# Attention maxima issued further ahead of the rows made from them, in a fused four-layer kernel on eight cores

## What was changed

Pair 2 takes its maximum off by the diagonal and no longer by a row, so four turns are left and the maxima and turns are 68. PACE is raised in pairs 0 to 5, and all of them are issued by the end of pair 5. ScalarE copies a turned row after the first block of the pair before, where it did so after the third. VectorE evacuates the second half of the value rows after the maxima of head 5, where it did so after head 3.

```diff
-ROW_PAIRS = (2, 3, 4, 5, 6)
-DIAG_PAIRS = (0, 1, 7)
+ROW_PAIRS = (3, 4, 5, 6)
+DIAG_PAIRS = (0, 1, 2, 7)
...
-PACE = (21, 29, 38, 47, 56, 65, 69, 69)
-TURN = {(c - 1, 2): c for c in ROW_PAIRS}
+PACE = (22, 32, 42, 51, 60, 68, 68, 68)
+TURN = {(c - 1, 0): c for c in ROW_PAIRS}
...
             diagonals(0, 0)
             diagonals(1, 1)
+            diagonals(2, 2)
             pool.wait_ge(S["wo_hi"], 1)
...
             ffn_low(5)
-            diagonals(7, 2)
+            diagonals(7, 3)
             heads_out(1)
...
                 if hd in (0, 1):
                     low_qk(hd + 2)
-                if hd in (1, 3):
-                    value_rows(hd // 2)
+                if hd in (1, 5):
+                    value_rows(hd // 4)
```

## The program it belongs to

```python
def _attention(x, W_q, W_k, W_v, W_o):          # per core: x is 512 x 256, 16 heads of 16
    q = split(x @ W_q.T)
    k = split(x @ W_k.T)
    v = split(x @ W_v.T)
    attn = jax.nn.softmax(scale * jnp.einsum('bnqd,bnkd->bnqk', q, k), axis=-1)
    o = jnp.einsum('bnqk,bnkd->bnqd', attn, v)
    return o.transpose(0, 2, 1, 3).reshape(b, l, dm) @ W_o.T
```

## The kernel as it stood

| | before |
|---|---|
| time, median of 3 runs | 242.32 us (241.15 to 242.82) |
| the profiled execution, its own time | 243.97 us |
| span of its slowest core (all: 235.1 to 242.2) | 242.2 us |
| TensorE busy | 203.5 us, 84% |
| VectorE busy | 137.4 us, 57% |
| ScalarE busy | 104.3 us, 43% |
| GpSimd busy | 50.4 us, 21% |
| chain that ended last: DMA qpad<-mrow | 5% of the span |

### Its profile

The page is one execution under the profiler, slowest core; times in us unless marked ns, Lnnn a source line. Parts: engine busy times, 40 slices in busy tenths (PEclk is TensorE's granted clock), DMA queues, the critical chain, the costliest instruction groups (busy, mean ns, idle before and its releaser), DMA issues.

```text
span 242.2 us, 3118 instructions; the slowest of 8 cores (235.1 to 242.2 us)
## 1 busy us (share of the span) xinstructions
PE 203.5 (84%) x1160; PEld 125.9 (52%) x1160; DVE 137.4 (57%) x291; ACT 104.3 (43%) x162; POOL 50.4 (21%) x58
## 2 busy tenths in 40 slices
PE   0489799997995798999678959887899799999981
PEld 0487556764431366555323313222247699999951
DVE  0057797647551456987635535661405778778651
ACT  2078513032520344346733335654365576454353
POOL 6000000010216061313099700092140000000000
PEclk9999999999999999999958976997699999999999
DMA  6999999999998596749900000000000000000002
GB/s 130 276 330 336 309 330 337 345 329 257 298 299 311 172 350 224 189 143 132 115 0 1 0 6 0 1 2 0 0 3 0 0 3 0 3 1 1 3 0 87
DMA packets 8456, 32.22 MB, mean 133 GB/s; under 512 B 1296, under 2 KB 2488, under 8 KB 5880
## 3 DMA queue, kind: packets, MB, share of 16 engines
q1 hardware_dynamic: 7688, 31.02, 43.3%
q10 hardware_dynamic: 752, 0.99, 1.5%
HBM read 29.34 MB, written 2.62 MB: 132 GB/s over the span
## 4 chain that ended last, share of the span: by engine, by line
PE 55%; DMA 14%; ACT 11%; DVE 10%; SPq 4%; issue 3%; POOL 1%; POOLq 1%; ACTq 0%; DVEq 0%
PE pair L993 17%; PE pair L1199 7%; DMA up_raw<-in_up_wT 5%; PE pair L1207 5%; PE pair L1221 5%; DMA qpad<-mrow 5%; DMA chunk<-in_gen_w 5%; PE val_ps L993 4%; PE gate_ps L993 4%; SPq L331 3%; PE gen_down_ps L1030 3%; DVE mx L898 2%; ACT pbuf L476 2%; ACT denb L476 2%; PE y_ps L1080 2%
## 5 line engine op out<-in xcount | busy, mean ns | idle before, releaser
L898 DVE TENSOR_REDUCE mx<-pair 128x1 f32<-128x512 f32 x64 | 41.7, 686 | 32.0 <-PE pair L1199 32.0
L476 ACT ACTIVATE pbuf<-pair 128x1024 f32<-128x1024 f32 x32 | 32.6, 1022 | 42.3 <-PE pair L1207 27.9
L1199 PE MATMUL pair<-kring,qpad 128*128 128x512 f32 x64 | 29.7, 509 | 1.8 <-DVE kring L876 0.9
L1199 PEld LDWEIGHTS pair<-kring,qpad 128*128 128x128 f32 x64 | 12.3, 205 | 22.2 <-DVE mx L898 12.1
L1207 PE MATMUL pair<-qpad,kring 49*128 49x512 f32 (+1 forms) x64 | 17.4, 552 | 4.6 <-DMA qpad<-mrow 4.6
L1221 PE MATMUL pair<-pbuf,vaug 128*32 128x512 f32 (+1 forms) x160 | 19.9, 605 | 1.1 <-ACT on L476 1.1
L1009 PE MATMUL pair<-ident_b 128*128 128x512 bf16 x45 | 13.4, 393 | 4.2 <-DMA qpad<-mrow 4.2
L1207 PEld LDWEIGHTS pair<-qpad,kring 49*128 49x128 f32 (+1 forms) x64 | 6.5, 207 | 16.4 <-issue 10.6
L397 POOL TENSOR_TENSOR rows_lo<-xres,rows_hi 128x256 fp32r<-128x256 f32 x3 | 2.4, 807 | 57.0 <-DVE rows_hi L761 57.0
L476 ACT ACTIVATE qT<-qT_ps 128x1024 bf16<-128x1024 bf16 x4 | 4.1, 1024 | 20.3 <-PE qT_ps L1070 20.3
L456 POOL TENSOR_TENSOR diag<-neg_ident,mx 128x512 fp32r<-128x512 f32 x6 | 7.1, 1186 | 25.9 <-DVE mx L898 18.0
(11 more groups left out here) (239 smaller groups left out, 479.6 us busy)
## 6 DMA issues: line engine op xcount, KB each, us to landing
chunk<-in_gen_w SPq DMA_DIRECT2D x16, 1024.0 KB, 15.9
up_raw<-in_up_wT SPq DMA_DIRECT2D x4, 512.0 KB, 11.7
down_raw<-in_down_wT SPq DMA_DIRECT2D x1, 1024.0 KB, 14.2
fgate_raw<-in_gate_wT SPq DMA_DIRECT2D x1, 1024.0 KB, 7.3
fhid_raw<-in_hid_wT SPq DMA_DIRECT2D x1, 1024.0 KB, 9.7
fout_raw<-in_out_wT SPq DMA_DIRECT2D x1, 1024.0 KB, 11.9
k_parts<-k_stage SPq DMA_DIRECT2D x2, 512.0 KB, 2.8
qpad<-q_parts SPq DMA_DIRECT2D x6, 128.0 KB, 4.5
```

The source lines that it names most:

```text
L476: return nc.scalar.activation(out, in_, fn, **kw)
L898: v.tensor_reduce(mx[:, n:n + 1], mx_bank((hd, qt)), AX, ALU.max).then_inc(S["mx"], 1)
L1199: mm(mx_bank((hd, qt)), qpad[:, hd, qt * P:(qt + 1) * P], kring[:, hd // 2, :], start=True, stop=True) \
```

## Expected

TensorE sets the order in the score stage, its longest idle time ended by a row's DMA; -5.6 us (waits, diagonal products), -5 us (clock) and +1.5 us (VectorE) made about -9 us: 233 us, range 227 to 240.

## Measured

Run time went down by 3.2%.

| | before | changed |
|---|---|---|
| time, median of 4 runs each, same chip | 241.99 us (241.15 to 242.82) | 234.92 us (233.2 to 236.83) |
| ratio | | 0.968 (95% interval 0.961 to 0.976) |
| span of the slowest core in the profiled execution (all) | 242.2 us (235.1 to 242.2) | 232.6 us (227.4 to 232.6) |

The kernel became faster by 7.1 us. Ratios and their intervals use undisturbed executions alone, and two kernels further down have no ratio because two of their four executions were disturbed: the one with pair 2 put back by the row (undisturbed: 230.75 and 232.01 us) and the one with the raised pace alone (231.05 and 231.36 us).

What follows compares the result with a forecast made beforehand.

Steps and rivals of the forecast that it cites:

- the row waits of pairs 3 to 6: Score stage, TensorE idle until a pair's row of maxima returns by DMA: 5.4 us before, expected to vanish.
- 1.5 us of wait for pair 2's diagonals: Pair 2, TensorE waiting for GpSimd's diagonals: 1.5 us expected to stay, replacing the row wait of 3.42 us.
- 1.7 us for their products: Pair 2, eight extra matmuls for the diagonals: some 0.43 us a block, 1.7 us added in all.
- the clock term: Score stage, three dips of the granted clock costing up to 2.7 us each: 5 us expected back in all.
- the waits of the forecast: Score stage, TensorE's idle time: -8.8 us for rows, +1.5 us for pair 2's diagonals, +1.5 us for VectorE.
- the term for VectorE: Pairs 1 to 5, maxima crowded there make TensorE wait for VectorE: about 1.5 us given back.
- a way to a slower kernel: Score stage: maxima outrun VectorE, pairs 6 and 7 idle at low clock, about 244 us; slower by over 1%: 0.06.

## Looking back

### Why the prediction was right in direction and 2 us too large

The main cause of the 7.1 us is that the rows of maxima are asked for about half a pair earlier. (A row is a pair's maxima, turned by TensorE, copied by ScalarE and brought back by a DMA, for which TensorE waits ahead of the pair.) Two settings do this together: the raised pace of the products for the maxima, and ScalarE's copies two blocks earlier. The turn for pair 3 now starts 6.4 us ahead of that pair's first score product, where it started 2.9 us ahead. On the slowest core TensorE idled 8.8 us for rows before and 0.0 us after. The kernel before with only these two settings changed took 233.1 us where it took 243.2 us; the changed kernel with only these two put back took 241.5 us against 243.4 us.

- The prediction let the row waits of pairs 3 to 6 vanish. They did, to 0.0 us on every core. The Trainium skill, DMA: Bandwidth & Descriptors, section Rules for kernel authors, says to issue a transfer early, compute, and wait for it late; the trace agrees, 8.8 us against 0.0 us.
- It kept 1.5 us of wait for pair 2's diagonals and 1.7 us for their products. The waits measured 0.35 + 0.50 us. With the row of pair 2 put back that pair took 7.2 us, with the diagonal 10.2 us, so the waits and the products together are 3.0 us, which leaves about 2.1 us for the products. The total is close to the 3.2 us that were forecast because the two errors offset each other.
- What the forecast did not see is that the earlier turn alone would have cured pair 2. It weighed the diagonal against the old wait of 3.42 us; against an early row it costs 2 us over pairs 1 and 2 (18.4 us, where they took 16.4 us with the row put back). The diagonal pays (1.9 us, together with the later value rows) only while the turns are late.
- It gave 1.5 us back for waits of TensorE for VectorE, from maxima crowded into pairs 1 to 5. The idle time for VectorE's maxima rose from 0.8 to 2.4 us, so the size held, but by luck: VectorE was not too slow for them. It stood idle 2.26 us itself until ScalarE had evacuated a group's outputs, with TensorE's banks of maxima full behind it.
- The step that failed is the clock term, 5 us that the forecast took back from three dips of the granted clock in the score stage. Over the eight cores the granted clock in the stage, 95 to 181 us of before and 94 to 170 us after, is 0.908 and 0.941 in the mean. With levels of 1.0 and 0.5 that is 86 x 0.092 x 2 = 15.8 us at half rate before and 76 x 0.059 x 2 = 9.0 us after; the 6.8 us less are worth at most 3.4 us. Most of what is left went into a new dip behind a wait of 2.17 us in pair 4, on every core. With VectorE's spreading of the first group's softmax sums moved one head later that wait shrank to 0.69 us, the dip went, pair 4 fell from 12.4 to 7.8 us, and the kernel took 230.6 us, a ratio of 0.946 where the change alone has 0.968.

TensorE's idle time in the stage fell from 12.04 to 6.65 us in the mean of the cores, 5.4 us less, where the waits of the forecast come to 5.8 us less. So the waits and the products each came out within 0.4 us or so of the forecast, and the clock short by 1.6 us or more: -9 us forecast, -7.1 us measured. The idle time, the clock's 3.4 us at most and the products make up at most 6.7 of the 8.1 us by which the stage became shorter; the rest is not traced to a term. That the forecast lies within 2 us owes something to chance, as the term for VectorE had the right size for another reason and two errors offset each other in pair 2.

The forecast named a way to a slower kernel: waits that only move, and pairs 6 and 7 idling at a low clock once they have no maxima left. The first happened in part, as pair 4 became 2.6 us longer than before; the second did not slow the kernel, as pairs 6 and 7 became 3.1 and 1.3 us shorter.

### What to carry to other kernels

When an in-order engine waits for a transfer that its own earlier work sets off, move that work up before replacing the transfer: here a table of counts, with the copies moved to match, gave 10 us, and replacing one transfer by products cost 2 us on top of it. When one stream is moved ahead, look at each wait that stands in the middle of the streams that serve it: a step placed after head 11 was harmless until the pace reached it before its input was there. Count a wait of TensorE with the slow stretch that may follow it: 1.5 us of wait stood for 4.6 us in the mean of the cores.

### What the runs showed of the hardware

The same wait was followed by very different stretches at half rate. In the changed kernel TensorE idled 2.17 us at the same place on every core, and pair 4 then took from 10.7 us (two cores) to 13.4 us (three cores) in one execution. In the kernel before with only the raised pace and the earlier copies the same wait stood on every core too, and on two of them the granted clock stayed at 1.00 and pair 4 took 9.2 us.

Short waits were not always harmless either. Waits of 0.35 and 0.50 us, 1 us apart in pair 2, left the clock at 1.00 on all eight cores of the changed kernel in one execution. In a second one the same waits were followed by half rate on one core, and pair 2 took 11.7 us there, where the others took 10.1 or 10.2 us.

The spans of the eight cores lie several us apart (227.4 to 232.6 us in the changed kernel), and the metric takes the slowest of them. The score stage with its dips is one part of that (72.5 to 76.9 us), and the stretch ahead of it another (91.3 to 95.9 us).

The granted clock in these stretches has two levels, 0.5 and 1.0 (1.2 and 2.4 GHz): eight products with the values took 1.94 and 1.06 us. The Trainium skill, TensorE: Matmul & The Clock Gate, section What's actually happening, names the same two levels; the trace agrees in the score stage.
